# Two-layer attention kernel: maxima, transpose, projection and LayerNorm at other places behind the attention, f and g read in halves

## The chip, the cores and the metric

The kernel runs on one core of a Trainium2 chip. The metric is the device time of one execution in microseconds, the median of several runs. TensorE multiplies matrices, VectorE (DVE), ScalarE (ACT) and GpSimd (POOL) work element by element, SyncE (SP) issues the DMAs. The engines run side by side and are ordered by semaphores only.

## What is computed

The input is x of shape (16, 256, 32, 32): 16 images of 1024 tokens with 256 channels. Layer 0 is a transformer block, layer 1 a single-head attention over 32 channels:

```python
# layer 0, for each image, tokens x channels
q, k, v = split(layer_norm(x) @ w_qkv.T)            # 8 heads of 32
out = softmax(q @ k.T * 32 ** -0.5) @ v @ w_proj.T + b_proj
y = x + out
y = y + relu(layer_norm(y) @ w1.T + b1) @ w2.T + b2 # 256 -> 1024 -> 256
# layer 1, channels x tokens
f, g, h = wf @ y + bf, wg @ y + bg, wh @ y + bh     # 32 channels each
v = wv @ (h @ softmax(f.T @ g).T) + bv
result = v * gamma + y
```

## The kernel before

All data of an image stay in SBUF with channels on the partitions; its 1024 tokens are two chunks of 512 columns. Products are kept near fp32 accuracy by splitting each operand into a high and a low part. `triple` (L531) adds three products for each of two channel tiles, so a result of 128 x 512 is six matmuls. ScalarE makes the high part of an operand, VectorE the low part.

The softmax needs the maximum of each row before the exponentials. TensorE computes scores of one 128-row tile against 512 keys into one of the two PSUM banks of `maxp` (L584), VectorE reduces them to `mx` (L1092). When all are there, `mxc` combines them (L1096), TensorE transposes it (L588), VectorE negates it to `negm` (L1103) and a DMA (L378) places it as a 97th row beside q. The final scores (L617) then come out with the maximum subtracted and ScalarE takes the exponentials (L851). Layer 0 has 64 maximum tiles for each of two groups of four heads, layer 1 has 16.

`maxp` is a ring of two banks. Maxima, transposes ("turn"), the means and variances of LayerNorm ("mean", "var"), the projection ("proj") and q, k of group 0 all pass through it, in the order that `loop_segments` (L117 on) writes out by hand. A use may start once VectorE has read the one two places before. `ring` (L562 on TensorE, and a like function on VectorE) issues a segment or a part of it. The other PSUM pairs (`lin`) hold jobs: values ("vals0", "vals1"), the hidden layer ("up0_0" to "up1_3", "down0", "down1"), f, g, q1, h, k1; a job may start once the job three places before it is read.

Each engine has its own instruction list and runs it strictly in order. For each image: 32 steps of attention of layer 0, in which TensorE also computes maxima (of group 1, then those of group 0 of the next image) and the projection of chunk 0; then the stretch that the change touches: values of the next image, the last maxima of group 0 and their transpose, up0_0 to up0_3, the projection of chunk 1, mean and variance of chunk 1, down0, up1_0 to up1_3, down1, f and g and q1, the maxima of layer 1 with h and k1 between them, and the attention of layer 1 (L759, L762).

What hangs together in that stretch: the first LayerNorm chunk ends with `norm_scale` (L1156), `norm_hi` on ScalarE (L808) and `norm_lo` on VectorE (L1164), which up0_0 needs. The last heads are divided by their sums: `sums_copy` (L858), `den_recip` on ScalarE (L866, L868), three `quotient` steps on VectorE (L1179, L1182, L1186), `quot_split` on ScalarE (L875), `quotient_lo` (L1191); the projection (L535 into `maxp`) needs them. Its readout is L1128, GpSimd adds the two tiles for the mean (L450), the mean matmul is L592 and its subtraction L1108, squares on ScalarE (L794), their sum on GpSimd (L456), the variance matmul L596, its take L1113, logarithm and exponential (L800, L802), five `norm_scale` parts (L1145 to L1156). The hidden layer: relu (L931) and high part (L937) on ScalarE, `hidden_lo` (L1197) on VectorE; down is L659. f and g are read by L966 on ScalarE and L1244 on VectorE.

The segment lists around the change:

```python
segments["turn"] = maxima0 + [("turn", 0)] if more else []   # 6 maxima are left
segments["proj"] = [("proj", 1, m) for m in range(CT)]
segments["mean2"] = [("mean", 1, 1)]
segments["var2"] = [("var", 1, 1)]
segments["layer1"] = maxima(2, range(KT))
```

Of the kernel before, what the change touches and what calls it, by code (L numbers as in the profile page):

```python
# [31 lines left out]
F32 = mybir.dt.float32  # L32
# [5 lines left out]
P = 128  # L38
DH = 32
# [28 lines left out]
def attention_layers(nc, x, wqkv, wproj, w1, w2, wfgh, wv, vecs, out):  # L68
# [49 lines left out]
    def loop_segments(more, previous):  # L118
# [51 lines left out]
    with ExitStack() as ctx:  # L170
# [43 lines left out]
        def guess(g, n):  # L214
            return y[:, 0, 0:CH] if g + n == 0 else sq[:, 0, CH:2 * CH]
# [60 lines left out]
        y2_split = sem("y2_split")  # L276
        fg_hi = sem("fg_hi")
# [16 lines left out]
        READ["f"], READ["g"], READ["h"] = (fg_stacked, 1, 2), (fg_stacked, 2, 2), (vals1_ready, 1, 1)  # L294
# [210 lines left out]
        def _(pe):  # L505
# [33 lines left out]
            def projection(name, w, cols, src, chunks=range(NCH)):  # L539

                m = cols.stop - cols.start
                for n in chunks:
                    last = triple(pair(name)[0:m, n, :], w, cols, src, columns(n), range(CT))
                if n == NCH - 1:
                    last.then_inc(job_ready, 1)

# [116 lines left out]
            def image(pl, it):  # L663
# [54 lines left out]
                for n in range(NCH):  # L718
                    pe.wait_ge(y2_split, it * NCH + n + 1)
                    projection("f", wfhg_s, slice(0, 4 * DH), act, [n])  # L720
                    projection("g", wfhg_s, slice(4 * DH, 7 * DH), act, [n])
                    if pl.more:
                        if n == 0:
                            wait_pair(pe, pl, it, "q1")
                        projection("q1", wqkv_s, slice(P, C), nrm, [n])
                pe.wait_ge(fg_stacked, it * 2 + 2)
                for i in range(8):
                    ring(pl, it, "layer1", i, 8)
                    if i == 3:
# [6 lines left out]
                    if pl.more and i < 7 and i != 3:  # L736
                        if i == 0:
                            wait_pair(pe, pl, it, "k1")
                        part = i if i < 3 else i - 1
                        n = part // 3  # L740
                        last = triple(pair("k1")[:, n, :], wqkv_s, slice(C + P, 2 * C), nrm, columns(n), range(CT),
                                      range(part % 3 * 2, part % 3 * 2 + 2))
                        if part == 5:
                            last.then_inc(job_ready, 1)
# [40 lines left out]
        def _(sc):  # L785
# [153 lines left out]
            def image(pl, it):  # L939
# [6 lines left out]
                sums_copy(it, 1, 1)  # L946
                norm_hi(pl, it, 1, 0)
                den_recip(it, 1, 1)
                if pl.more:
                    vals_evac(pl, it, 0)  # L950
                    vals_evac(pl, it, 1)
# [12 lines left out]
                for i, (name, dst) in enumerate((("f", f_stack), ("g", g_stack))):  # L964
                    sc.wait_ge(job_ready, job_done(pl, it, name))
                    nc.scalar.activation(dst[0:3 * DH], pair(name)[0:3 * DH], ACT.Identity,  # L966
                                         bias=vec[0:3 * DH, V_BF + i:V_BF + i + 1]).then_inc(fg_hi, 1)
# [31 lines left out]
        def _(ve):  # L999
# [207 lines left out]
            def image(pl, it):  # L1207
# [19 lines left out]
                hidden_lo(it, 3)  # L1227
                ring(pl, it, "mean2")
# [12 lines left out]
                for i, (name, dst, row, col) in enumerate((("f", f_stack, 1, V_BF), ("g", g_stack, 2, V_BG))):  # L1241
                    ve.wait_ge(fg_hi, it * 2 + i + 1)
                    rows = slice(row * DH, row * DH + DH)
                    V.scalar_tensor_tensor(out=dst[rows], in0=pair(name)[rows].rearrange("p a b -> p (a b)"),  # L1244
                                           scalar=vec[rows, col:col + 1], in1=dst[rows].bitcast(F32),
                                           op0=ALU.add, op1=ALU.subtract).then_inc(fg_stacked, 1)
# [66 lines left out]
```

## Time and profile before

| | |
|---|---|
| median of 3 runs | 4424.14 us (4420.39 to 4428.01) |
| profiled execution | 4417.35 us, span 4415.6 us |
| TensorE busy | 4088.9 us, 93% |
| VectorE busy | 2576.6 us, 58% |
| ScalarE busy | 2032.1 us, 46% |
| GpSimd busy | 413.6 us, 9% |
| granted TensorE clock, mean | 0.951 of 2.4 GHz |

Times in the rows are microseconds from the start of the span; a duration beside a count covers the merged instructions together. In square brackets stands how long the engine sat idle before, and which instruction of which engine ended that. Starts of consecutive matmuls are closer than their durations, since they are pipelined.

### The profile page before, as it was taken

To read this page: it belongs to the slowest core of one execution; us is meant where nothing else is said; L and a number is where in the kernel's file an instruction comes from. 1 tells how busy PE (TensorE), PEld (TensorE's weight loads), DVE (VectorE), ACT (ScalarE), POOL (GpSimd) and SP (SyncE) were. 2 spreads that over 40 slices of the span, in tenths; PEclk is the share of its full clock that TensorE was granted. 3 is DMA by queue.
4 is the path that set the end of the run, shared out by engine and by line. 5 is a ranking of instruction groups with operands and counts; after the bars stand their busy time and mean duration, and the time that the engine had idled before them with its cause. 6 is when DMAs were issued, how large, how long until landed. Compare 5 with 4: busy or idle time off the path is not lost.

```text
span 4415.6 us, 49189 instructions
## 1 busy us (share of the span) xinstructions
PE 4088.9 (93%) x19892; PEld 2109.5 (48%) x19892; DVE 2576.6 (58%) x3698; ACT 2032.1 (46%) x2321; POOL 413.6 (9%) x330
## 2 busy tenths in 40 slices
PE   4998999999999998999999999999999989999997
PEld 3345463454635445464454635446354454634534
DVE  2764656656566564656646566565665647566544
ACT  1253544545454453544535454454544545445453
POOL 2100101001010100101001010010101001010000
PEclk9799999999999999998989999899999999999998
DMA  2111101111020111101111011111201111011100
GB/s 79 38 30 41 46 20 39 30 46 41 27 57 23 39 29 41 46 20 39 30 41 46 20 41 27 48 39 32 55 20 39 30 41 46 20 39 30 33 16 10
DMA packets 55186, 158.41 MB, mean 36 GB/s; under 512 B 14800, under 2 KB 17584, under 8 KB 54960
## 3 DMA queue, kind: packets, MB, share of 16 engines
q1 hardware_dynamic: 54960, 155.26, 13.3%
q8 instruction: 158, 2.59, 0.3%
q14 instruction: 68, 0.56, 0.0%
HBM read 36.91 MB, written 16.78 MB: 12 GB/s over the span
## 4 chain that ended last, share of the span: by engine, by line
PE 74%; DVE 15%; ACT 6%; issue 2%; DMA 1%; POOL 1%; SPq 0%; ACTq 0%; POOLq 0%; DVEq 0%
PE maxp L584 16%; PE lin L636 11%; PE lin L640 11%; PE lin L535 11%; PE lin L617 8%; DVE mx L1092 7%; PE maxp L535 4%; PE lin L659 4%; PE lin L759 3%; PE lin L552 2%; DVE xc L1108 2%; ACT pr L851 2%; PE maxp L596 1%; PE maxp L592 1%; ACT pr L931 1%
## 5 line engine op out<-in xcount | busy, mean ns | idle before, releaser
L1092 DVE TENSOR_REDUCE mx<-maxp 128x1 f32<-128x512 f32 x2304 | 1540.5, 687 | 927.0 <-PE maxp L584 911.3
L851 ACT ACTIVATE pr<-lin 128x1024 f32<-128x1024 f32 x1152 | 1146.0, 1021 | 1189.1 <-PE lin L617 1185.8
L584 PE MATMUL maxp<-ks,qs 96*128 96x512 f32 x2304 | 1068.8, 481 | 101.3 <-DVE mx L1092 34.1
L584 PEld LDWEIGHTS maxp<-ks,qs 96*128 96x128 f32 x2304 | 444.0, 197 | 1056.7 <-DVE mx L1092 903.6
L617 PE MATMUL lin<-qs,ks 97*128 97x512 f32 x2304 | 797.3, 436 | 44.2 <-DMA qs<-negm 41.8
L617 PEld LDWEIGHTS lin<-qs,ks 97*128 97x128 f32 x2304 | 440.8, 199 | 326.2 <-issue 170.2
L636 PE MATMUL lin<-pr,vals 128*32 128x512 f32 x4096 | 559.1, 618 | 2.8 <-ACT pr L851 1.2
L640 PE MATMUL lin<-pr,ones 128*32 128x512 f32 x4096 | 549.7, 609 | 0.0
L535 PE MATMUL lin<-act,w_s 128*128 128x512 f32 x1536 | 375.7, 399 | 19.1 <-DVE act L1164 19.1
L659 PE MATMUL lin<-ks,w_s 128*128 128x512 f32 x1024 | 334.0, 407 | 0.0
L535 PEld LDWEIGHTS lin<-act,w_s 128*128 128x128 f32 x1536 | 289.0, 190 | 92.4 <-DVE act L1164 22.6
L1197 DVE TENSOR_TENSOR qs<-pr,ks 128x1024 fp32r<-128x1024 f32 x128 | 156.6, 1223 | 260.0 <-ACT ks L937 260.0
L931 ACT ACTIVATE pr<-lin,bias 128x512 f32<-128x512 f32 x256 | 162.0, 684 | 220.6 <-PE lin L535 220.6
L659 PEld LDWEIGHTS lin<-ks,w_s 128*128 128x128 f32 x1024 | 193.1, 189 | 57.8 <-issue 11.5
L450 POOL TENSOR_TENSOR sq<-y 128x512 f32<-128x512 f32 x32 | 40.9, 1278 | 1834.7 <-DVE y L1128 1834.7
L659 PE MATMUL lin<-qs,w_s 128*128 128x512 f32 x512 | 202.4, 395 | 0.0
L450 POOL TENSOR_TENSOR sq<-xc 128x512 f32<-128x512 f32 x32 | 41.0, 1280 | 1392.5 <-DVE sq L1076 1273.0
L759 PE MATMUL lin<-pr,vals 128*32 128x512 f32 x512 | 162.4, 718 | 6.0 <-ACT pr L851 4.2
L640 PEld LDWEIGHTS lin<-pr,ones 128*32 128x32 f32 x4096 | 89.8, 109 | 161.9 <-issue 161.9
L762 PE MATMUL lin<-pr,ones 128*32 128x512 f32 x512 | 162.2, 718 | 0.0
L636 PEld LDWEIGHTS lin<-pr,vals 128*32 128x32 f32 x4096 | 82.2, 109 | 165.7 <-issue 116.5
L937 ACT CAST ks<-pr 128x1024 fp32r<-128x1024 f32 x128 | 134.3, 1049 | 4.1
(119 smaller groups left out, 3303.8 us busy)
## 6 DMA issues: line engine op xcount, KB each, us to landing
qs<-xc SPq DMA_DIRECT2D x192, 128.0 KB, 2.3
ks<-y SPq DMA_DIRECT2D x192, 128.0 KB, 2.4
qs<-act SPq DMA_DIRECT2D x192, 128.0 KB, 2.3
ks<-act SPq DMA_DIRECT2D x192, 128.0 KB, 2.3
xc<-in_x SPq DMA_DIRECT2D x16, 1024.0 KB, 4.9
xin<-in_x SPq DMA_DIRECT2D x16, 1024.0 KB, 7.0
out_y<-y SPq DMA_DIRECT2D x32, 512.0 KB, 2.8
xc<-in_w SPq DMA_DIRECT2D x2, 512.0 KB, 4.8
```

What stands on the lines that cost most here:

```text
L535: last = pe.matmul(dst, w[:, a, t, cols], src[:, b, t, tok], start=i == 0, stop=i == len(products) - 1)
L584: last = pe.matmul(bank, q[:, t * P:t * P + P], k[:, columns(n)], start=True, stop=True)
L617: last = pe.matmul(lin[:, idx % 2, i, :], k[0:NEG + 1, kt * P:kt * P + P], q[0:NEG + 1, columns(n)], start=True, stop=True)
L636: pe.matmul(att_o[j * DH:j * DH + DH, :], vals[:, kt, (G * g + j) * DH:(G * g + j + 1) * DH], pr[:, (idx + j // 2) % 4, j % 2, :], start=k ...
L640: last = pe.matmul(att_d[j * DH:j * DH + DH, :], ones[:, :], pr[:, (idx + j // 2) % 4, j % 2, :], start=kt == 0, stop=kt == KT - 1)
L659: last = pe.matmul(pair(name)[:, m, :], w2_s[:, a, k, m * P:m * P + P], b[:, k, :], start=k == 0 and i == 0, stop=k == HT - 1 and i == 2)
L759: pe.matmul(att_o[n * DH:n * DH + DH, :], vals1[:, k, :], pr[:, idx % 4, n, :], start=k == 0, stop=k == KT - 1)
L762: last = pe.matmul(att_o[2 * DH + n * DH:3 * DH + n * DH, :], ones[:, :], pr[:, idx % 4, n, :], start=k == 0, stop=k == KT - 1)
L851: nc.scalar.activation(pr[:, idx % 4, :, :], lin[:, idx % 2, :, :], ACT.Exp, scale=scale).then_inc(exp_done, 1)
L931: nc.scalar.activation(hid32[:, e, :], pair(f"up{n}_{j}")[:, e, :], ACT.Relu, bias=bias[:, B_FFN + 2 * j + e:B_FFN + 2 * j + e + 1]).then_ ...
L1092: V.tensor_reduce(mx[:, n, item:item + 1], bank, AX.X, ALU.max).then_inc(ring_read, 1)
L1197: V.tensor_tensor(hid_lo[:, 2 * j:2 * j + 2, :], pr[:, j, :, :], hid_hi[:, 2 * j:2 * j + 2, :].bitcast(F32), ALU.subtract).then_inc(hid_sp ...
```

## The change

The order of work is changed at two places, and nothing in what is computed.

Behind the attention of layer 0: the six last maxima of group 0 come in pairs behind values 0, values 1 and up0_0, without their transpose; the projection of chunk 1 directly behind the third pair; then up0_1, mean, up0_2, transpose, up0_3, and the variance inside down0 behind its first of eight blocks instead of its third. On ScalarE `den_recip` moves ahead of `norm_hi`, `quot_split` ahead of the second read of the values, and the square ahead of the third relu; its guess lies in another buffer. On VectorE the three quotient steps move ahead of `norm_lo`.

Before layer 1: f and g are read in halves of 512 columns by ScalarE and VectorE (four instructions each instead of two). When the first halves are stacked, the four maxima of the first four tiles against the first chunk are computed, two before g of chunk 1 and two behind it; the other 12 come in six parts of two, with h behind the first and a third of a chunk of k1 behind each.

```diff
-        segments["turn"] = maxima0 + [("turn", 0)] if more else []
+        segments["rest"] = maxima0 if more else []
         segments["proj"] = [("proj", 1, m) for m in range(CT)]
         segments["mean2"] = [("mean", 1, 1)]
+        segments["turn"] = [("turn", 0)] if more else []
         segments["var2"] = [("var", 1, 1)]
-        segments["layer1"] = maxima(2, range(KT))
+        segments["layer1 first"] = [("max", 2, t, 0) for t in range(KT // 2)]
+        segments["layer1"] = [("max", 2, t, 1) for t in range(KT // 2)] + maxima(2, range(KT // 2, KT))
...
         def guess(g, n):
-            return y[:, 0, 0:CH] if g + n == 0 else sq[:, 0, CH:2 * CH]
+            return {(0, 0): y[:, 0, 0:CH], (1, 1): y[:, 0, CH:2 * CH]}.get((g, n), sq[:, 0, CH:2 * CH])
...
@@ TensorE, hidden_down @@
-                    if k == 3:
+                    if k == 1:
                         beside()
...
@@ TensorE, behind the attention @@
                     values(0)
-                    ring(pl, it, "turn", 0, 4)
+                    ring(pl, it, "rest", 0, 3)
                     values(1)
-                    ring(pl, it, "turn", 1, 4)
+                    ring(pl, it, "rest", 1, 3)
                 pe.wait_ge(sums_copied, it * 4 + 4)
                 pe.wait_ge(norm_split[1], it * NCH + 1)
                 up(0, 0)
-                ring(pl, it, "turn", 2, 4)
+                ring(pl, it, "rest", 2, 3)
+                ring(pl, it, "proj")
                 up(0, 1)
-                ring(pl, it, "turn", 3, 4)
+                ring(pl, it, "mean2")
                 up(0, 2)
-                ring(pl, it, "proj")
+                ring(pl, it, "turn")
                 up(0, 3)
-                ring(pl, it, "mean2")
...
@@ TensorE, f and g @@
-                for n in range(NCH):
-                    pe.wait_ge(y2_split, it * NCH + n + 1)
-                    projection("f", wfhg_s, slice(0, 4 * DH), act, [n])
-                    projection("g", wfhg_s, slice(4 * DH, 7 * DH), act, [n])
...
-                pe.wait_ge(fg_stacked, it * 2 + 2)
-                for i in range(8):
-                    ring(pl, it, "layer1", i, 8)
-                    if i == 3:
...
+                pe.wait_ge(y2_split, it * NCH + NCH)
+                projection("f", wfhg_s, slice(0, 4 * DH), act, [1])
+                pe.wait_ge(fg_stacked, it * 4 + 2)
+                ring(pl, it, "layer1 first", 0, 2)
+                projection("g", wfhg_s, slice(4 * DH, 7 * DH), act, [1])
+                ring(pl, it, "layer1 first", 1, 2)
...
+                if pl.more:
+                    projection("q1", wqkv_s, slice(P, C), nrm, [1])
+                pe.wait_ge(fg_stacked, it * 4 + 4)
+                for i in range(6):
+                    ring(pl, it, "layer1", i, 6)
+                    if i == 0:
...
@@ ScalarE, behind the attention @@
                 sums_copy(it, 1, 1)
+                den_recip(it, 1, 1)
                 norm_hi(pl, it, 1, 0)
-                den_recip(it, 1, 1)
                 if pl.more:
                     vals_evac(pl, it, 0)
+                quot_split(it, 1, 1)
+                if pl.more:
                     vals_evac(pl, it, 1)
                 hidden(pl, it, 0)
-                quot_split(it, 1, 1)
                 hidden(pl, it, 1)
+                norm_square(pl, it, 1, 1)
                 hidden(pl, it, 2)
                 hidden(pl, it, 3)
-                norm_square(pl, it, 1, 1)
...
@@ VectorE, behind the attention @@
-                ring(pl, it, "turn", 0, 4)
-                norm_lo(pl, it, 1, 0)
-                ring(pl, it, "turn", 1, 4)
+                ring(pl, it, "rest", 0, 3)
                 for part in range(3):
                     quotient(it, 1, 1, part)
-                ring(pl, it, "turn", 2, 4)
+                norm_lo(pl, it, 1, 0)
+                ring(pl, it, "rest", 1, 3)
+                quotient_lo(it, 1, 1)
+                ring(pl, it, "rest", 2, 3)
+                ring(pl, it, "proj")
                 hidden_lo(it, 0)
-                ring(pl, it, "turn", 3, 4)
-                quotient_lo(it, 1, 1)
+                ring(pl, it, "mean2")
                 hidden_lo(it, 1)
+                ring(pl, it, "turn")
                 hidden_lo(it, 2)
-                ring(pl, it, "proj")
                 hidden_lo(it, 3)
-                ring(pl, it, "mean2")
                 ring(pl, it, "var2")
...
@@ VectorE, f and g @@
+                for n in range(NCH):
+                    for i, (name, dst, row, col) in enumerate((("f", f_stack, 1, V_BF), ("g", g_stack, 2, V_BG))):
+                        ve.wait_ge(fg_hi, it * 4 + n * 2 + i + 1)
...
+                    if n == 0:
+                        ring(pl, it, "layer1 first")
                 ring(pl, it, "layer1")
```

## Rows read from the trace of the kernel before

**Rows 1.** The page's first line, the whole program
```profile
span 4415.6 us, 49189 instructions
```

**Rows 2.** Windows: stretch and length, busy time (instructions) per engine, PEclk, DMA share, GB/s
```profile
1490.70:1756.60 265.90, 251.09 (x1242) 129.26 (x1240) 159.92 (x229) 126.89 (x145) 25.40 (x20) 0.97 0.14 36
1756.60:2026.70 270.10, 255.35 (x1240) 131.38 (x1240) 160.09 (x229) 126.93 (x145) 25.39 (x20) 0.94 0.14 36
423.30:4164.00 3740.70, 3533.04 (x17347) 1818.19 (x17347) 2239.46 (x3206) 1776.34 (x2030) 355.51 (x280) 0.96 0.14 36
```

**Rows 3.** Waits of TensorE: for whom, us in total, times, longest
```profile
PE maxp L588 <- DVE mxc L1096: 36.7, 33, 1.3
PE maxp L592 <- POOL sq L450: 35.9, 17, 21.9
PE maxp L596 <- POOL sq L456: 35.6, 18, 11.6
...
PE maxp L584 <- DVE ks L1244: 19.3, 16, 2.5
PE lin L535 <- DVE act L1164: 19.1, 17, 3.4
```

**Rows 4.** Timeline of TensorE behind the attention: start, duration, instruction, idle before
```profile
1657.55 0.64 PE L584 MATMUL maxp<-ks,qs 96*128 96x512 f32 x2
...
1665.59 0.27 PE L588 MATMUL maxp<-ident,mxc 128*32 128x128 f32 x1 [1.12 <-DVE mxc L1096]
...
1675.11 1.10 PE L592 MATMUL maxp<-sq,avg 128*128 128x512 f32 x2 [0.88 <-POOL sq L450]
...
1690.69 11.41 PE L535 MATMUL lin<-act,w_s 128*128 128x512 f32 x48 [0.98 <-DVE act L1164]
```

**Rows 5.** Windows of a stretch at low clock and of one with four waits
```profile
1761.60:1771.80 10.20, 10.13 (x35) 3.37 (x34) 6.92 (x11) 3.80 (x4) 0.00 (x0) 0.50 0.00 0
1664.50:1690.70 26.20, 22.01 (x90) 16.41 (x90) 13.24 (x20) 10.08 (x13) 2.53 (x2) 1.00 0.01 2
```

**Rows 6.** Timeline of GpSimd behind the attention
```profile
1673.69 1.27 POOL L450 TENSOR_TENSOR sq<-y 128x512 f32<-128x512 f32 x1 [32.84 <-DVE y L1128]
```

**Rows 7.** Timeline of VectorE behind the attention
```profile
1659.19 0.68 DVE L1179 TENSOR_TENSOR sq<-sq 128x512 f32<-128x512 f32 x1
1659.91 0.69 DVE L1182 SCALAR_TENSOR_TENSOR sq<-sq 128x512 f32<-128x512 f32 x1
...
1661.24 1.29 DVE L1092 TENSOR_REDUCE mx<-maxp 128x1 f32<-128x512 f32 x2
...
1682.77 0.69 DVE L1113 TENSOR_SCALAR sq<-maxp 128x512 f32<-128x512 f32 x1 [3.71 <-PE maxp L596]
...
1689.41 1.23 DVE L1164 TENSOR_TENSOR act<-xc,act 128x1024 fp32r<-128x1024 f32 x1 [1.11 <-ACT act L808]
```

**Rows 8.** Timeline of ScalarE behind the attention
```profile
1654.18 0.63 ACT L868 ACTIVATE sq<-sq 128x512 f32<-128x512 f32 x1
...
1661.01 1.27 ACT L931 ACTIVATE pr<-lin,bias 128x512 f32<-128x512 f32 x2 [2.25 <-PE lin L535]
```

**Rows 9.** Timeline of TensorE from f and g to h
```profile
1713.10 2.96 PE L535 MATMUL lin<-act,wfhg_s 128*128 128x512 f32 x12
...
1722.72 0.74 PE L584 MATMUL maxp<-ks,qs 96*128 96x512 f32 x2 [1.12 <-DVE ks L1244]
...
1727.63 1.97 PE L733 MATMUL lin<-ident,sq 32*128 32x32 f32 x16
```

**Rows 10.** Timeline of VectorE from the low half of y to the combined maxima
```profile
1715.82 1.23 DVE L1255 TENSOR_TENSOR act<-y,act 128x1024 fp32r<-128x1024 f32 x1 [1.11 <-ACT act L879]
1720.01 1.28 DVE L1244 SCALAR_TENSOR_TENSOR qs<-lin,vec,qs 32x1024 fp32r<-32x1024 f32 x1 [2.97 <-ACT qs L966]
...
1723.27 5.16 DVE L1092 TENSOR_REDUCE mx<-maxp 128x1 f32<-128x512 f32 x8 [0.60 <-PE maxp L584]
...
1736.20 0.17 DVE L1096 TENSOR_TENSOR mxc<-mx 128x8 f32<-128x8 f32 x1
```

**Rows 11.** Timeline of TensorE, first up of the last image
```profile
4298.44 11.39 PE L535 MATMUL lin<-act,w_s 128*128 128x512 f32 x36 [3.43 <-DVE act L1164]
```

More of the change, by code:

```diff
@@ L545, in projection @@
                     last.then_inc(job_ready, 1)
+                elif name in ("f", "g"):
+                    last.then_inc(fg_half, 1)
             def keys_first(dst, src, k, w):
@@ L717, in image, with k1_part @@
                 wait_pair(pe, pl, it, "g")
-                for n in range(NCH):
-                    pe.wait_ge(y2_split, it * NCH + n + 1)
-                    projection("f", wfhg_s, slice(0, 4 * DH), act, [n])
-                    projection("g", wfhg_s, slice(4 * DH, 7 * DH), act, [n])
[L722 to L725, printed above, removed]
-                pe.wait_ge(fg_stacked, it * 2 + 2)
-                for i in range(8):
-                    ring(pl, it, "layer1", i, 8)
-                    if i == 3:
+                pe.wait_ge(y2_split, it * NCH + 1)
+                projection("f", wfhg_s, slice(0, 4 * DH), act, [0])
+                projection("g", wfhg_s, slice(4 * DH, 7 * DH), act, [0])
+                if pl.more:
+                    wait_pair(pe, pl, it, "q1")
+                    projection("q1", wqkv_s, slice(P, C), nrm, [0])
+                pe.wait_ge(y2_split, it * NCH + NCH)
[4 more added lines that the diff above has]
+                ring(pl, it, "layer1 first", 1, 2)
+                def k1_part(part):
+                    n = part // 3
+                    last = triple(pair("k1")[:, n, :], wqkv_s, slice(C + P, 2 * C), nrm, columns(n), range(CT),
+                                  range(part % 3 * 2, part % 3 * 2 + 2))
+                    if part == 5:
+                        last.then_inc(job_ready, 1)
+                if pl.more:
[4 more added lines that the diff above has]
+                    if i == 0:
                         pe.wait_ge(h_copied, it + 1)
@@ L735, in image @@
                         last.then_inc(job_ready, 1)
-                    if pl.more and i < 7 and i != 3:
-                        if i == 0:
+                        if pl.more:
                             wait_pair(pe, pl, it, "k1")
[L739 to L744, printed above, removed]
+                    if pl.more:
+                        k1_part(i)
                 ring(pl, it, "turn1")
@@ L946, in image @@
                 sums_copy(it, 1, 1)
+                den_recip(it, 1, 1)
                 norm_hi(pl, it, 1, 0)
[L948 removed]
                 if pl.more:
                     vals_evac(pl, it, 0)
+                quot_split(it, 1, 1)
+                if pl.more:
                     vals_evac(pl, it, 1)
                 hidden(pl, it, 0)
[L953 removed]
                 hidden(pl, it, 1)
+                norm_square(pl, it, 1, 1)
                 hidden(pl, it, 2)
                 hidden(pl, it, 3)
[L957 removed]
                 norm_guess(pl, it, 1, 1)
@@ L963, in image @@
                 y2_split_hi(it, 1)
[L964 to L967, printed above, removed]
+                for n in range(NCH):
+                    for i, (name, dst) in enumerate((("f", f_stack), ("g", g_stack))):
+                        if n == 0:
+                            sc.wait_ge(fg_half, it * 2 + i + 1)
+                        else:
+                            sc.wait_ge(job_ready, job_done(pl, it, name))
+                        nc.scalar.activation(dst[0:3 * DH, columns(n)], pair(name)[0:3 * DH, n, :], ACT.Identity,
+                                             bias=vec[0:3 * DH, V_BF + i:V_BF + i + 1]).then_inc(fg_hi, 1)
                 nc.scalar.copy(h_rows.rearrange("p (a b) -> p a b", b=CH), pair("f")[NEG:P]).then_inc(h_copied, 1)
@@ L1238, in image @@
                 y2_split_lo(it, 1)
[L1241 to L1246, printed above, removed]
+                for n in range(NCH):
+                    for i, (name, dst, row, col) in enumerate((("f", f_stack, 1, V_BF), ("g", g_stack, 2, V_BG))):
+                        ve.wait_ge(fg_hi, it * 4 + n * 2 + i + 1)
+                        rows = slice(row * DH, row * DH + DH)
+                        V.scalar_tensor_tensor(out=dst[rows, columns(n)], in0=pair(name)[rows, n, :],
+                                               scalar=vec[rows, col:col + 1], in1=dst[rows, columns(n)].bitcast(F32),
+                                               op0=ALU.add, op1=ALU.subtract).then_inc(fg_stacked, 1)
+                    if n == 0:
+                        ring(pl, it, "layer1 first")
                 ring(pl, it, "layer1")
```

3 lines of the change are left out of this document (2 added, 1 removed).

## Prediction

> **What bounds the kernel.** I read the page first, then TensorE's waits, then one image as a timeline of TensorE, VectorE, ScalarE and GpSimd, and last the granted clock of short stretches. The span is 4415.6 us [rows 1], and in each of the 16 images TensorE is the engine that is nearly always busy: it computes for some 251 to 255 us of 266 to 270 us [rows 2]. So a wait of TensorE lengthens the image by itself, and an instruction moved on another engine is worth what it does to such a wait. The waits of TensorE that this change can reach are five, each about once per image [rows 3]: for the last maximum before its transpose (1.11 us a time, 15 of the 33 of them before the transpose that is moved), for GpSimd's sum before "mean2" (0.88), for its sum before "var2" (1.24), for the low half of the second LayerNorm before the second "up" (0.98), and for the stacked g before layer 1 (1.12). The sums of the two GpSimd rows hold the start of the program too, where there is nothing to cover them; the single values are those of the image shown [rows 4]. Two further waits stand at the end of layer 1 (transpose, then the DMA that places the maxima) and stay as they are.
>
> The image shown runs from 1490.7 to 1756.6 us, 265.9 us; its neighbour takes 270.1 us with the same work [rows 2]. The difference is the clock: 0.97 against 0.94 granted. Right after the start of the neighbour TensorE is granted 0.50, that is 1.2 instead of 2.4 GHz, for 10.2 us, while it is busy throughout [rows 5]. From the end of image 0 to the end of image 14 are 3740.7 us for 14 periods, 267.2 us each [rows 2] (ends by the last matmul of layer 1); three of the 14 are like the neighbour.
>
> **Between attention and down0: the removed waits.** Before, the order on TensorE is values, maxima, up0_0, maxima, up0_1, maximum and transpose, up0_2, projection, up0_3, mean2, down0 with var2 after three of its eight blocks. Each of transpose, mean2 and var2 stands too close behind what it needs: 1.12, 0.88 and 1.24 us, and up1_0 waits 0.98 us for the norm that starts with var2 [rows 3, 4]. These are 4.22 us per image. In the new order the projection comes right after up0_0 and the last maxima, and a whole "up" (12 matmuls at 0.24 us, from 48 in 11.41 us [rows 4], 2.8 us) stands between projection and mean2, and another one between mean2 and the transpose. Transpose: the last maximum is long read, wait gone. mean2: two readouts of the projection, of which only the last lies behind its end (0.7 us), then GpSimd's 1.27 us [rows 6], 2.0 to 2.3 us with handovers, under the 2.8 us: gone, with 0.5 us to spare. If that cover were missing it would cost up to the old 0.88 us. var2: squares are summed some 4 us before its new place after the first block of down0, gone. The second norm: from the take of var2 to the end of the low half VectorE, ScalarE and VectorE need 1682.77 to 1690.64, 7.87 us [rows 7]. The new var2 is taken behind hidden_lo of the fourth "up", by my count at 1679.5, so the low half ends at 1687.3, and TensorE reaches up1_0 at 1688.4: gone, with 1 us to spare. hidden_lo of the third and fourth "up" are finished well before the blocks that read them.
>
> **Between attention and down0: the added waits.** VectorE now computes the three quotient steps (0.69 us each, a start every 0.72 us by the like chain of the same engine [rows 7]) ahead of the low half of the first norm, and takes two maxima before them, where it took one. up0_0 needs that low half. VectorE: two maxima from 1654.9 to 1656.1 (a pair takes 1.29 us [rows 7]), three quotient steps to 1658.2, low half of 1.23 us to 1659.4. ScalarE does not end last: its logarithm and exponential for the quotient (the exponential ended at 1654.8 [rows 8]) move 1 us ahead, the cast of the norm 1.3 us back, both before 1656. TensorE has values and four maxima up to 1658.24 (the second pair starts at 1657.55, before it one maximum more at 0.23 us, and 0.47 us for the pair [rows 4]), and then waits until 1659.4. That is a new wait of 1.2 us in each image. Behind the waiting up0_0 stand the third pair of maxima and the projection. The second added wait: the projection follows immediately on a pair of maxima and uses the same two banks of the ring. It must wait until VectorE has read the first of the pair, 0.69 us after a matmul of 0.40 us, while TensorE has issued 0.47 us: 0.6 to 0.75 us. The heads themselves are stacked in time (quotient at 1658.3, its cast 0.7 us later, its low part behind two maxima at 1661.2, against 1662.7 for the projection). Sum: 4.22 - 1.2 - 0.7 = 2.3 us gained per image. Bounds: 1.3 (another 1.0 us of hidden chain late, the size of the old norm wait) and 3.0 (the new bank wait not there).
>
> **Queues.** SyncE's DMA of the maxima of group 0 waits for the transpose, so it goes out about 7 us later; it is needed by the next image only. Behind it on that queue stand the loads, which wait for the second norm anyway. GpSimd has nothing behind its two sums. All of these: 0.
>
> **Layer 1.** Before: f and g of chunk 0, q1, f and g of chunk 1, q1 from 1713.10, then the wait of 1.12 us until 1722.72 [rows 9], then 16 maxima which VectorE reads one after the other. The first 8 reductions take 5.16 us, 0.645 each; from 1723.27 to the combination at 1736.20 all 16 take 12.9 us, of which 10.3 are reductions and 2.6 gaps, most of it around the sixteen tiny matmuls of h (1.97 us) [rows 9, 10]. So this stretch is VectorE's. The change takes 4 of the 16 reductions out of it, into the time when TensorE computes g of chunk 1 and q1. Step by step from 1713.10: f and g of chunk 0 are issued at +2.8. Their readout on ScalarE comes behind the cast of y and on VectorE behind y's low half, which ends at 1717.05, +3.95 [rows 10]; each half costs 0.69 us at most on VectorE (128x512, as in [rows 7], against 1.28 for the whole [rows 10]) and 0.64 on ScalarE (two of that size in 1.27 us [rows 8]). So both halves are stacked at +5.2, and TensorE arrives at +5.6: no wait. Two maxima, g, two maxima, q1 end at +9.4 (8.5 as before and four maxima at 0.23). VectorE has read the four maxima at +9.1, and only then the halves of chunk 1, which are queued behind them: +10.4. So the wait of TensorE moves and hardly shrinks, 1.0 instead of 1.12 us; behind it stand 12 maxima, h and k1. From +10.9 the 12 reductions take 7.7 us and the gap at h 1.5 us: combination at +20.1, before at 1736.20, +23.1. Gain 3.0 us. The additional readout time (two more instructions of about 0.1 us excess on each engine) is inside these numbers.
>
> Against this stands that h now follows directly on the wait, and TensorE may be granted 0.50 sooner, while the k1 matmuls are still to do: a part of two maxima and two k1 matmuls would take 4 x 0.46 = 1.8 us (twice the 0.23) instead of VectorE's 1.29, for two or three parts. That takes back 0.8 to 1.2 us, but the old time held some of it too. I take 2.4 us, with 1.5 and 3.2 as bounds.
>
> **Sum.** 15 images with a next one: 2.3 + 2.4 = 4.7 us each, 70.5 us. In the last image there are no values and no maxima of a next image to cover; up0_0 already waits 3.43 us [rows 11] and would wait 1.9 us more, against 3.1 us of the mean2, var2 and norm waits removed and about 3 us in layer 1: 4 us. Together 74.5 us. The profiled execution took 4417.35 us, 6.8 us under the median of the three runs, 4424.14; it would come to 4343, the median to 4350.
>
> **The rivals.**
> A. *The new phase falls on the long clock pattern in every image.* The half rate is granted or not by short stretches; the new waits shift where they fall. Three of the 14 periods are at 270 us now. All of them there: 270.1 - 267.2 = 2.9 us x 15 = 44 us, giving 4394. For it: the wait before h is in the same place as the old one and followed by lighter work. Against: it is 3 us less light work.
> B. *The phase falls well*, all images like the one of 265.9 us or with less half rate behind layer 1: 1.3 x 15 = 20 us less, 4330. With the half-clock stretches of layer 1 shortened too, down to 4305.
> C. *The covers are short.* mean2 or the second norm still come late and the moved reductions free nothing because f and g of chunk 1 are queued behind them: what stays is 1.3 us and 1.5 us, 2.8 x 15 + 1 = 43 us, 4381.
> D. *Slower: the clock falls in the dense stretch after the attention.* The trace shows that a wait of 0.9 to 1.2 us amid dense matmuls leaves the grant at 1.00 (26.2 us with four such waits [rows 5]). But the short wait at the start of the next image is followed by 10.2 us at 0.50. If the new 1.2 us wait and the 0.7 us bank wait, 4 us apart, did this each time, the dense work at half rate would lose 0.5 us per us. The gain of 4.7 us is used up from 9.4 us of half rate per image on; with one such stretch of 10.2 us for each of the two waits the loss is 10.2 us and the result (10.2 - 4.7) x 15 = 83 us above the median of before, 4507. This would have to happen in the densest part of the kernel.
> The Trainium skill, "TensorE: Matmul & The Clock Gate", section "A second HAM failure mode: psum-queue depth-cycling", describes that short idle times between groups of matmuls which cycle through PSUM banks make the clock swing between its two levels. By that rule D is what would happen, 4507; by the rows of the four waits in [rows 5] it is not.
> E. *The change does nothing measurable*: the waits only change place (1.12 in layer 1 to 1.0, 4.22 to 1.9 and further waits behind them that no row shows), 4415 to 4433.
>
> **How the numbers follow.** Forecast 0.55, range of its own 4330 to 4372 (the bounds of both terms together, 2.8 and 6.2 us per image, would give 4378 and 4327). A 0.14, B 0.13, C 0.09, D 0.04, E 0.05. From 4315 to 4400 lie the forecast, A, C and most of B. A measurement of this kernel can tell 0.2%, about 9 us, from no change, so faster means below 4415: forecast, A, B and C, 0.91; within, E 0.05; slower, D 0.04.
>
> **What the profile after would show.** Waits: L588 for the maxima's combination once per image (end of layer 1), not twice; no wait of the mean and var matmuls on GpSimd beyond those of the program's start; a new wait of "lin<-act,w_s" for act of about 1.2 us at up0_0; one of the projection for VectorE's maxima, 0.7 us; the wait at layer 1 for ks still there with 1.0 us. From the first f matmul to the combination of the maxima 20 us instead of 23. Period near 262.5 us. Wrong would be: a PEclk of 0.50 between 5 and 40 us after the attention (D); mean2 or var2 still waiting (C); a wait above 2 us before up0_0, which would mean that ScalarE or the quotient chain is longer than I count; a VectorE stretch in layer 1 that still spans 12 us.

## The result and the profile after

The changed kernel takes 4352.4 us (median of 4 runs, 4351.2 to 4353.0) against 4422.3 us (4419.1 to 4428.0): ratio 0.984, 95% interval 0.982 to 0.986, 70 us less. The forecast was 4350. The span of the profiled execution is 4350.6 us, 65.0 us under the 4415.6 of [rows 1].

Waits of TensorE after, same columns as [rows 3]; L593 is the transpose, L597 mean, L601 var, "lin L538" the hidden layer, "maxp L538" the projection and q, k, L589 the maxima:

```profile
PE lin L622 <- DMA qs<-negm: 43.0, 18, 2.6
PE maxp L589 <- DVE mx L1111: 33.8, 52, 2.7
PE maxp L597 <- POOL sq L453: 28.7, 17, 22.1
PE lin L538 <- DVE act L1183: 22.5, 16, 5.9
PE maxp L589 <- DVE ks L1264: 22.3, 16, 2.7
...
PE maxp L601 <- POOL sq L459: 15.6, 2, 11.6
...
PE maxp L593 <- DVE mxc L1115: 11.7, 18, 1.1
...
PE maxp L538 <- DVE mx L1111: 8.3, 15, 0.6
```

The transpose of group 0 waits no more: 18 waits are left of 33. The variance waits only at the start of the program (2 times). "lin L538" had been the wait before the second half of the hidden layer and is now another one, of 1.11 us before up0_0. The bank wait of the projection is new, 0.55 us in 15 images. The mean's wait fell from 0.88 to (28.7 - 22.1) / 16 = 0.41 us, it did not go. The wait for g before layer 1 grew from 1.12 to 1.31 us.

TensorE behind the attention in an image of the changed kernel (start, duration, instruction, idle before), for [rows 4]:

```profile
1641.12 0.64 PE L589 MATMUL maxp<-ks,qs 96*128 96x512 f32 x2
1642.87 3.02 PE L538 MATMUL lin<-act,w_s 128*128 128x512 f32 x12 [1.11 <-DVE act L1183]
1645.73 0.63 PE L589 MATMUL maxp<-ks,qs 96*128 96x512 f32 x2
1646.91 3.06 PE L538 MATMUL maxp<-act,wproj_s 128*128 128x512 f32 x12 [0.55 <-DVE mx L1111]
1649.80 2.97 PE L538 MATMUL lin<-act,w_s 128*128 128x512 f32 x12
1653.17 1.10 PE L597 MATMUL maxp<-sq,avg 128*128 128x512 f32 x2 [0.40 <-POOL sq L453]
...
1671.79 11.32 PE L538 MATMUL lin<-act,w_s 128*128 128x512 f32 x48
```

Three waits of together 2.06 us stand where four of 4.22 us stood, and the long row of 48 "up" matmuls begins without one.

VectorE before layer 1 in the same image, for [rows 10]:

```profile
1696.83 1.22 DVE L1277 TENSOR_TENSOR act<-y,act 128x1024 fp32r<-128x1024 f32 x1 [1.11 <-ACT act L893]
1698.08 0.74 DVE L1264 SCALAR_TENSOR_TENSOR qs<-lin,vec,qs 32x512 fp32r<-32x512 f32 x1
1698.86 0.75 DVE L1264 SCALAR_TENSOR_TENSOR ks<-lin,vec,ks 32x512 fp32r<-32x512 f32 x1
1700.19 1.29 DVE L1111 TENSOR_REDUCE mx<-maxp 128x1 f32<-128x512 f32 x2 [0.59 <-PE maxp L589]
1702.05 1.29 DVE L1111 TENSOR_REDUCE mx<-maxp 128x1 f32<-128x512 f32 x2 [0.57 <-PE maxp L589]
1703.37 0.74 DVE L1264 SCALAR_TENSOR_TENSOR qs<-lin,vec,qs 32x512 fp32r<-32x512 f32 x1
1704.14 0.75 DVE L1264 SCALAR_TENSOR_TENSOR ks<-lin,vec,ks 32x512 fp32r<-32x512 f32 x1
1705.48 1.29 DVE L1111 TENSOR_REDUCE mx<-maxp 128x1 f32<-128x512 f32 x2 [0.59 <-PE maxp L589]
1708.51 1.29 DVE L1111 TENSOR_REDUCE mx<-maxp 128x1 f32<-128x512 f32 x2 [1.74 <-PE maxp L589]
1710.09 1.29 DVE L1111 TENSOR_REDUCE mx<-maxp 128x1 f32<-128x512 f32 x2 [0.29 <-PE maxp L589]
1711.96 3.88 DVE L1111 TENSOR_REDUCE mx<-maxp 128x1 f32<-128x512 f32 x6 [0.59 <-PE maxp L589]
1715.88 0.17 DVE L1115 TENSOR_TENSOR mxc<-mx 128x8 f32<-128x8 f32 x1
```

The readouts of chunk 1 end at 1704.9, 10.8 us after the first f matmul at 1694.10, and the combination of the maxima stands at 21.8 us, where it stood at 23.1. TensorE's clock in this image (windows, columns as in [rows 2]):

```profile
1708.60:1712.00 3.40, 3.40 (x9) 2.21 (x8) 2.52 (x5) 0.00 (x0) 0.00 (x0) 0.50 0.00 0
1712.00:1718.90 6.90, 3.71 (x13) 1.75 (x12) 6.39 (x10) 1.11 (x1) 0.00 (x0) 0.99 0.00 1
1718.90:1725.70 6.80, 6.54 (x22) 1.99 (x22) 0.26 (x1) 2.96 (x3) 0.00 (x0) 0.50 0.71 163
...
420.70:4100.90 3680.20, 3511.68 (x17347) 1813.74 (x17347) 2247.90 (x3234) 1783.16 (x2058) 369.30 (x280) 0.97 0.14 37
```

The clock is at 1.2 GHz twice around layer 1, for 3.4 and 6.8 us. The last row is the 14 periods from the end of image 0 to that of image 14: 262.9 us each, 4.3 us less than in [rows 2].

To compare kernels I cut each of those 14 periods at four starts of TensorE in the timeline: the last four softmax-sum matmuls of layer 0, the first matmul of up1_0, the first of f, the first scores of layer 1. Mean stage times in us, and in brackets the time at 1.2 GHz within the stage; each row comes from one execution:

| run | attention of layer 0 | to up1_0 | to f | f to scores | layer-1 attention | period |
|---|---|---|---|---|---|---|
| before | 161.5 (5.9) | 39.69 (0) | 22.43 (0) | 26.51 (7.6) | 17.10 (8.0) | 267.20 (21.5) |
| changed | 161.7 (6.6) | 37.46 (0) | 22.30 (0) | 24.99 (4.1) | 16.48 (6.6) | 262.87 (17.3) |
| e1_behind_only | 161.0 (4.9) | 37.46 (0) | 22.31 (0) | 26.43 (7.3) | 16.35 (6.4) | 263.54 (18.5) |
| e2_layer1_only | 161.5 (6.3) | 39.70 (0) | 22.44 (0) | 25.99 (6.7) | 16.42 (6.5) | 266.01 (19.5) |
| e3_mean2_quiet | 161.7 (6.6) | 36.80 (0) | 22.30 (0) | 24.65 (3.1) | 16.61 (6.7) | 262.05 (16.3) |
| e4_norm_lo_first | 161.7 (6.8) | 36.12 (0) | 22.30 (0) | 26.30 (7.2) | 16.42 (6.5) | 262.83 (20.5) |
| e5_halves_early | 161.8 (7.1) | 37.46 (0) | 22.31 (0) | 25.06 (7.1) | 16.31 (6.3) | 262.93 (20.5) |
| e6_all_three | 161.5 (6.1) | 35.45 (0) | 22.31 (0) | 24.41 (4.2) | 16.87 (7.5) | 260.52 (17.8) |
| e7_pad6 | 161.0 (5.1) | 37.46 (0) | 23.70 (0) | 25.65 (6.0) | 16.40 (6.4) | 264.21 (17.6) |
| e8_pad12 | 161.5 (6.3) | 37.46 (0) | 25.10 (0) | 25.26 (5.8) | 16.42 (6.4) | 265.74 (18.5) |
| e9_h_later | 161.1 (5.4) | 37.47 (0) | 22.30 (0) | 25.32 (4.7) | 16.53 (6.8) | 262.66 (16.8) |
| e10_no_early_maxima | 161.5 (6.1) | 37.46 (0) | 22.30 (0) | 26.40 (6.1) | 16.46 (6.6) | 264.07 (18.8) |
| e11_all_three_h_later | 161.0 (5.1) | 35.45 (0) | 22.31 (0) | 24.14 (5.0) | 16.81 (7.4) | 259.70 (17.6) |

Nothing was moved within the two attention stages, so their spread shows what the clock costs there. Layer 1's runs from 16.31 us with 6.3 at 1.2 GHz to 17.10 with 8.0, layer 0's from 161.0 with 4.9 to 161.8 with 7.1: an estimate of some 0.4 us for each us at 1.2 GHz, and the other rows lie near it.

### The profile page after: what moved, and what is told of

It is laid out like the page before. It is cut to its first block, busy times and chain, and to the rows that moved or that the text cites. A ratio compares the mean times of both kernels' runs of the same rounds, so it can differ in the third digit from the quotient of the medians.

```text
span 4350.6 us, 49269 instructions
## 1 busy us (share of the span) xinstructions
PE 4063.8 (93%) x19892; PEld 2103.3 (48%) x19892; DVE 2585.7 (59%) x3730; ACT 2040.0 (47%) x2353; POOL 429.4 (10%) x330
## 4 chain that ended last, share of the span: by engine, by line
PE 78%; DVE 14%; ACT 3%; issue 2%; POOL 1%; DMA 1%; SPq 0%; ACTq 0%; DVEq 0%
PE maxp L589 16%; PE lin L641 12%; PE lin L645 11%; PE lin L538 11%; PE lin L664 8%; PE lin L622 8%; DVE mx L1111 8%; PE maxp L538 4%; PE lin L773 3%; ACT pr L865 2%; PE maxp L597 1%; PE maxp L601 1%; DVE xc L1127 1%; PE lin L557 1%; POOL sq L453 1%
## 5 line engine op out<-in xcount | busy, mean ns | idle before, releaser
L589 PE MATMUL maxp<-ks,qs 96*128 96x512 f32 x2304 | 1054.2, 477 | 99.9 <-DVE mx L1111 33.8
L589 PEld LDWEIGHTS maxp<-ks,qs 96*128 96x128 f32 x2304 | 441.4, 196 | 1041.0 <-DVE mx L1111 882.3
L538 PE MATMUL lin<-act,w_s 128*128 128x512 f32 x1536 | 378.5, 402 | 22.5 <-DVE act L1183 22.5
L538 PEld LDWEIGHTS lin<-act,w_s 128*128 128x128 f32 x1536 | 288.2, 189 | 103.3 <-issue 37.2
L453 POOL TENSOR_TENSOR sq<-y 128x512 f32<-128x512 f32 x32 | 55.7, 1740 | 1741.2 <-DVE y L1147 1741.2
```

What stands on the lines that cost most here:

```text
L538: last = pe.matmul(dst, w[:, a, t, cols], src[:, b, t, tok], start=i == 0, stop=i == len(products) - 1)
L589: last = pe.matmul(bank, q[:, t * P:t * P + P], k[:, columns(n)], start=True, stop=True)
```

## The experiments

The kernel before took 4422.3 us in the comparison above and about 4416 in those of the runs below. So beside the time of each run stands what it saves against the kernel before of its own comparison; the changed kernel saves 70 us. The 95% intervals are some 7 us to either side.

**Each half of the change alone.** The first run has the segments, ScalarE's and VectorE's order behind the attention as changed, and the layer-1 part as before; the second the reverse. The core of the first, against the changed kernel:

```diff
-        segments["layer1 first"] = [("max", 2, t, 0) for t in range(KT // 2)]
-        segments["layer1"] = [("max", 2, t, 1) for t in range(KT // 2)] + maxima(2, range(KT // 2, KT))
+        segments["layer1"] = maxima(2, range(KT))
...
-                for n in range(NCH):
-                    for i, (name, dst) in enumerate((("f", f_stack), ("g", g_stack))):
+                for i, (name, dst) in enumerate((("f", f_stack), ("g", g_stack))):
```

> Only the part behind the attention is changed; f, g and the maxima of layer 1 are as before. Theory S (the stage sum): the stretch from the last sums matmul of the attention to up1_0 is 37.46 us as in the changed kernel (39.69 before), the rest as before, so 15 x 2.2 + 2 = 35 us less than before, 4387 to 4391. Theory P (the clock decides: what a removed wait brings depends on where the stretches at 1.2 GHz then fall, and the period settles on few values): the period does not fall by 2.2 us but lands on a value of its own, with the half-rate time in the other stages moved by more than 1 us per image; 4360 to 4380 or above 4400.

Measured 4361.4 us, ratio to before 0.988 (0.986 to 0.989), 55 us less than the 4416.1 us of the kernel before on that chip. The stage to up1_0 is 37.46 us as expected; it explains 14 x 2.2 us, and the rest came from stages that were not touched: 0.5 us in the attention of layer 0 and 0.75 us in layer 1's, where the time at 1.2 GHz fell by 1.0 and 1.7 us. Theory P is right on the time, S on the stage. That the clock is the reason is argued from these stages; no run holds it fixed.

> Only the part before layer 1 is changed (halves of f and g, four maxima earlier, h behind the first pair). Theory S: f to the first scores of layer 1 takes 25.0 us (26.5 before), everything else as before, so 15 x 1.5 + 2 = 25 us less, about 4398. The forecast's step had 2.4 us, 4384. Theory P: the half-rate time in that stretch and in the layer-1 attention falls by 4 to 5 us per image as in the changed kernel (7.6 to 4.1 and 8.0 to 6.6), which alone is worth 2 us, so about 4390; or it lands elsewhere.

4398.9 us, ratio 0.996 (0.995 to 0.998), 17 us less. The absolute time is what theory S had, but counted from the 4416.1 us of this comparison its 25 us would be 4391. The stage itself gave 0.5 us, not 1.5; 0.7 us came in the layer-1 attention, with 1.5 us less at 1.2 GHz. The two halves together, 55 + 17 = 72 us, make up the whole.

**The mean's wait.** GpSimd's sum for the mean took 2.19 us where I had reckoned with the 1.27 of [rows 6]. While it ran, VectorE did the low half of up0_0, both operands and the result in SBUF. GpSimd and VectorE in the changed kernel:

```profile
1650.83 2.19 POOL L453 TENSOR_TENSOR sq<-y 128x512 f32<-128x512 f32 x1 [26.64 <-DVE y L1147]
```

```profile
1650.00 0.75 DVE L1147 SCALAR_TENSOR_TENSOR y<-maxp,bias,xin 128x512 f32<-128x512 f32 x1 [0.65 <-PE maxp L538]
1650.67 1.21 DVE L1216 TENSOR_TENSOR qs<-pr,ks 128x1024 fp32r<-128x1024 f32 x1
```

```diff
-                hidden_lo(it, 0)
                 ring(pl, it, "mean2")
+                hidden_lo(it, 0)
```

> The changed kernel with one exchange on VectorE: the low half of up0_0 (hidden_lo 0) comes behind the mean subtraction instead of ahead of it. Theory G (GpSimd's sum takes 2.19 us instead of 1.28 because VectorE's SBUF-to-SBUF subtraction runs at the same time): the sum falls to 1.3 us, the 0.40 us wait of the mean matmul goes, 15 x 0.4 = 6 us less, 4346. Theory Q (the sum is slow for another reason, its place or its data): it stays at 2.2 us, the wait stays, time unchanged.

The sum of the same place with VectorE idle, and the mean matmul behind it, which has no idle time left:

```profile
1643.90 1.29 POOL L453 TENSOR_TENSOR sq<-y 128x512 f32<-128x512 f32 x1 [26.64 <-DVE y L1147]
```

```profile
1642.87 2.96 PE L538 MATMUL lin<-act,w_s 128*128 128x512 f32 x12
1645.66 1.02 PE L597 MATMUL maxp<-sq,avg 128*128 128x512 f32 x2
```

Theory G is right: 1.29 us, wait gone. The time is 4339.7 us (4335.1 to 4352.5), ratio to before 0.984 (0.982 to 0.986), 76 us saved: 6 more than the changed kernel, as expected, but the intervals overlap. The four executions have mean granted clocks of 0.960, 0.959, 0.958 and 0.954, the shortest time with the highest: one kernel can differ by 17 us from one execution to the next with its clock. The profiled one took 4337.5 us.

The stage got 0.66 us shorter for a wait of 0.40. So 0.26 us beyond the idle time went with the wait. Most of that shows in the rows: the twelve "up" matmuls start 2.79 us ahead of the mean matmul here, against 3.37 with the wait (1649.80 to 1653.17).

The Trainium skill, "GPSIMD Engine Reference", section "1. Specifications", says that GpSimd's SBUF interfaces are shared with VectorE and contend with VectorE instructions that have two SBUF inputs. The trace agrees: the sum was 0.9 us longer beside such an instruction of 1.21 us.

**The wait before up0_0.**

```diff
+                norm_lo(pl, it, 1, 0)
                 for part in range(3):
                     quotient(it, 1, 1, part)
-                norm_lo(pl, it, 1, 0)
```

> The changed kernel with the low half of the first norm ahead of the three quotient steps on VectorE, as in the kernel before. Theory V (the 1.11 us wait before up0_0 is VectorE's queue order alone): the wait goes, the projection finds its heads stacked and keeps the 0.55 us bank wait; 15 x 1.1 = 17 us less, 4335. Rival R: the quotient then comes too late for the projection, whose wait grows from 0.55 us by as much as the other shrinks; 4350.

4347.2 us, ratio 0.984 (0.983 to 0.986), 69 us saved where the changed kernel saves 70, so none of the 17 us expected on top, and its period is the same within 0.04 us. The waits are as V has it: TensorE goes from the maxima into up0_0 without a wait, and the projection keeps its 0.55 us:

```profile
1636.57 0.63 PE L589 MATMUL maxp<-ks,qs 96*128 96x512 f32 x2
1637.04 2.95 PE L538 MATMUL lin<-act,w_s 128*128 128x512 f32 x12
1639.83 0.63 PE L589 MATMUL maxp<-ks,qs 96*128 96x512 f32 x2
1641.01 3.05 PE L538 MATMUL maxp<-act,wproj_s 128*128 128x512 f32 x12 [0.55 <-DVE mx L1111]
```

The stage is 1.34 us shorter (a wait of 1.11 and, as above, some 0.2 us with it), and the stage from f to the scores, in which no instruction is moved, 1.31 us longer. Its clock in one image, and the 14 periods:

```profile
1700.50:1707.40 6.90, 6.90 (x22) 5.33 (x22) 2.97 (x5) 0.37 (x1) 0.00 (x0) 0.51 0.00 0
...
416.80:4096.40 3679.60, 3526.10 (x17347) 1832.24 (x17347) 2249.41 (x3234) 1783.23 (x2058) 369.38 (x280) 0.96 0.14 37
```

```profile
1699.73 2.90 PE L752 MATMUL lin<-ident,sq 32*128 32x32 f32 x16
```

```profile
1704.25 1.29 DVE L1111 TENSOR_REDUCE mx<-maxp 128x1 f32<-128x512 f32 x2 [3.36 <-PE maxp L589]
```

TensorE is at 1.2 GHz for 6.9 us instead of 3.4 here, and during h and the k1 matmuls: h takes 2.90 us instead of 1.97, and before the fourth pair of maxima VectorE waits 3.36 us instead of 1.74. All 14 periods are 262.8 to 263.0 us. So in this stage the lower clock took back what the order had given; why the clock falls earlier here is not shown.

**The readouts of chunk 1.**

```diff
-                    if n == 0:
-                        ring(pl, it, "layer1 first")
+                    ring(pl, it, "layer1 first", n, 2)
```

> The changed kernel with the readout of the halves of chunk 1 of f and g placed on VectorE between the two pairs of early maxima, not behind both. Theory H (the 1.31 us wait before layer 1 is these two readouts queued behind the maxima): the wait falls under 0.5 us and the stretch from f to the layer-1 scores by about 1 us, 25.0 to 24.0. In time, theory S (stage sum): 15 us less, 4337; theory P (the clock's stretches move with the period): the stage gains, the period does not follow by the same amount.

4350.7 us, ratio 0.985 (0.984 to 0.987), 65 us saved: no gain over the changed kernel. VectorE has the readouts done and goes from the early maxima straight on to the next, and TensorE's wait of 1.31 us is gone; the 0.51 us left in its place is for a bank:

```profile
1699.25 0.74 DVE L1264 SCALAR_TENSOR_TENSOR qs<-lin,vec,qs 32x512 fp32r<-32x512 f32 x1
1700.28 0.75 DVE L1264 SCALAR_TENSOR_TENSOR ks<-lin,vec,ks 32x512 fp32r<-32x512 f32 x1 [0.28 <-ACT ks L985]
1701.06 2.64 DVE L1111 TENSOR_REDUCE mx<-maxp 128x1 f32<-128x512 f32 x4
1705.73 1.29 DVE L1111 TENSOR_REDUCE mx<-maxp 128x1 f32<-128x512 f32 x2 [2.04 <-PE maxp L589]
```

So H is right on the cause of the wait and wrong on the stage: 25.06 us, with 7.1 us of it at 1.2 GHz instead of 4.1. Again the period is 262.9.

**All three together.** The edits of the last three runs in one kernel.

> Mean sum undisturbed, low half of the norm first, halves of chunk 1 early, together. Theory S: 0.66 + 1.34 + 1.0 = 3.0 us per image, 45 us less than the changed kernel, 4307. Theory P: the waits go from the trace, but the period settles near 262.8 or one step lower at 259.4, by what the half-rate stretches add; with 259.4 it is 4300, with 262.8 4350.

4312.8 us (4311.5 to 4318.7), ratio to before 0.977 (0.976 to 0.979), 103 us saved. The period is 260.5 us, 2.35 less than in the changed kernel; the stages touched give 2.6 of it (2.0 to up1_0 and 0.6 in layer 1). Theory S had 3.0 us and 4307 us: 0.65 us per image too much, of which 0.4 in layer 1. Neither value of theory P was met. Two small gains that each vanished alone, 0.0 and -0.1 us of period, and one of 0.8 are 2.35 us together.

**A longer image.** Six matmuls more in the densest stretch, and in a second run (j < 2) twelve.

```diff
             def hidden_up(name, n, j):
+                if n == 1 and j < 1:
+                    triple(pair(name)[:, 0, :], w1_s, slice(0, P), act, columns(n), range(CT))
```

> The changed kernel with six more matmuls (1.4 us at full rate) ahead of up1_0, whose result is overwritten; nothing else. Theory S: each period 1.4 us longer, 264.3, time +22 us, 4374. Theory P: the phase moves, so the period lands elsewhere, most likely near 266.2 (one step above 262.8, +50 us) or with half-rate time changed by over 1 us per image.

4368.1 us, ratio 0.989 (0.988 to 0.991), 48 us saved, 22 less than the changed kernel; period +1.34 us for a stage that is 1.40 us longer.

> The changed kernel with twelve more matmuls (2.8 us at full rate), six ahead of up1_0 and six ahead of up1_1. Theory S: 265.7 per period, +45 us, 4397, and twice the step of the run with six. Theory P: near 266.2 as the run with six, so the second six cost nearly nothing, or a step apart.

4398.6 us, ratio 0.996 (0.995 to 0.998), 17 us saved, 53 less than the changed kernel where S had 45; period +2.87 us for 2.80. Theory S holds for both in the mean period. The strong form of P, that the period settles on few values whatever is done, falls. Single images still differ with their time at 1.2 GHz: with twelve more, ten of the 14 periods are 266.1 to 266.3 us and the others 264.1 to 265.0, and with six they run from 261.6 to 265.6 us with between 10 and 20 us at 1.2 GHz.

**Where h stands.** h goes from behind the first of the last six pairs of maxima to behind the fourth.

```diff
-                    if i == 0:
+                    if i == 3:
                         pe.wait_ge(h_copied, it + 1)
```

> The changed kernel with the sixteen small matmuls of h behind the fourth pair of the last twelve maxima, where the kernel before had its h, instead of behind the first. Theory C (h directly behind the 1.31 us wait is what lowers the clock early and stretches the reductions): the pairs after the wait run without gaps, the stretch at 1.2 GHz starts later, f to the layer-1 scores 24.3 us instead of 25.0. Rival: the gap of 1.7 us that h opens on VectorE is the same wherever it stands, the stage stays within 0.3 us of 25.0, only the half-rate time moves.

4351.1 us, ratio 0.986 (0.984 to 0.988), 65 us saved, no gain over the changed kernel. The stage is 25.3 us, 0.3 longer, not 0.7 shorter; theory C falls, and the rival stands, at the edge of its 0.3 us. The wait for g, 22.3 us in 16 images, is unchanged.

**Without the early maxima.** Halves read as changed, but the four maxima behind both.

```diff
                 pe.wait_ge(fg_stacked, it * 4 + 4)
+                ring(pl, it, "layer1 first")
                 for i in range(6):
```

> The changed kernel with the halves of f and g, but all four early maxima behind the readout of chunk 1 on both engines. Theory M (the moved maxima carry the gain of the layer-1 part): the stage is as long as before, 26.2 to 26.5 us. Theory W (reading in halves alone already takes away the 1.12 us wait, and the moved maxima bring it back as 1.31 us because the readout is queued behind them): wait under 0.3 us, stage 25.0 to 25.5 us, so that the moved maxima are worth under 0.5 us.

4372.3 us, ratio 0.990 (0.989 to 0.991), 44 us saved, 26 less than the changed kernel. TensorE's wait for g is down to 0.16 us, and still the stage is 26.40 us as before the change:

```profile
1706.55 0.73 PE L589 MATMUL maxp<-ks,qs 96*128 96x512 f32 x2 [0.16 <-DVE ks L1262]
1707.83 1.10 PE L589 MATMUL maxp<-ks,qs 96*128 96x512 f32 x2 [0.55 <-DVE mx L1109]
```

```profile
1713.73 1.29 DVE L1109 TENSOR_REDUCE mx<-maxp 128x1 f32<-128x512 f32 x2 [2.79 <-PE maxp L589]
```

The stretch is VectorE's: a wait of TensorE that disappears there returns as a wait for a free bank. Theory M's stage is met and W's is not: reading in halves alone brings 0.1 us, and with the moved maxima the stage is 1.4 us shorter. How much of the 1.4 is the maxima and how much the clock is not separated: this kernel has 2.0 us more at 1.2 GHz in the stage and VectorE waits 2.79 us at h instead of 1.74, and e4_norm_lo_first, with the maxima moved and 7.2 us at 1.2 GHz, takes 26.30 us.

**The fastest version.** The three edits and h behind the fourth pair.

> Mean sum undisturbed, low half of the norm first, halves of chunk 1 early, and h behind the fourth pair. Stage sum: as the run with all three, 260.5 us per period, minus 0 to 0.7 us: 4302 to 4313. If h's place only moves the stretches at 1.2 GHz, within 5 us of 4313.

4300.9 us (4297.6 to 4302.1), ratio to before 0.974 (0.972 to 0.976), 115 us saved: 2.6% faster than the kernel before, where the change brought 1.6%. It is 12 us better than with h at its place, more than the 5 us for which the move would only shift the clock's stretches, though the same move did nothing on the changed kernel. Of the 0.82 us per period, 0.27 lie in the stage that was edited and 0.5 in the attention of layer 0, with 1.0 us less at 1.2 GHz. Its periods repeat in threes, 261.5, 259.1 and 257.6 us, with 24, 17 and 10 us at 1.2 GHz.

## Why the prediction was right

The time was right to 2 us and its main term too, but one step failed, one term was too large and one was left out, and the last two came out against each other. The 2 us are in part luck: from one profiled execution to the other the time fell by 65 us where 74.5 were forecast (to 4352.4, not 4343). The 4350 starts from a median that lay 6.8 us above the profiled execution, and that made up for most of the difference.

- **Behind the attention: 2.3 us per image forecast, 2.23 measured** (39.69 to 37.46). The wait before up0_0 was forecast at 1.2 and is 1.11, the bank wait of the projection at 0.7 and is 0.55. The waits of transpose, var2 and the second norm are gone. In idle time that is 4.22 - 2.06 = 2.16 us.
- **mean2: the step "gone, with 0.5 us to spare" failed.** 0.41 us is left. The step took GpSimd's 1.27 us from a place where VectorE was idle. e3_mean2_quiet shows the cause: VectorE's subtraction at the same time makes it 2.19 us.
- **Layer 1: 2.4 us forecast with a lower bound of 1.5, measured 1.52 in the mean of the stage** (26.51 to 24.99); this term was mis-sized. Its working had 3.0 us from the positions, combination at +20.1, and took 0.6 off for the clock. In the image shown the combination stands at +21.8, 1.3 us gained. Readouts of 0.75 us started every 0.78 us put the first of the last 12 maxima 0.5 us later than counted, with a wait of 1.31 instead of 1.0 us. VectorE's gap at h is 1.74 instead of 1.5 us, and the gaps of 0.29 and 0.59 us within the stretch at 1.2 GHz are 0.9 us where 0.6 net had been set aside. Even the 1.52 is not the order's alone: with the layer-1 part by itself (e2_layer1_only) the stage is 0.53 us shorter, with 6.7 us at 1.2 GHz instead of 4.1. Right is that TensorE's wait stays and that a shorter one alone is no gain (e10_no_early_maxima).
- **The clock: not in the sum.** Apart from the 0.6 us in layer 1 the sum took the mix of before. It changed by 4.1 us less at 1.2 GHz per period. The layer-1 attention, where nothing was moved, became 0.62 us shorter with 1.4 us less of it, and the attention of layer 0 0.19 us longer with 0.7 us more, in line with the 0.4 us for each us above; most of the rest lies in the layer-1 stage and is part of its 1.52. With 0.13 us from up1_0 to f, the terms are 2.23 + 1.52 + 0.62 + 0.13 - 0.19 = 4.3 us per period against 4.7 forecast. The last image brought 1.9 us instead of 4.
- **The rivals.** A did not happen: the changed kernel has none of the periods of 270 us, ten of 14 lie at 262.5 to 262.8 us. B has its sign, less time at 1.2 GHz, but not its size: outside layer 1's stage it brought 0.4 us per period, not 1.3. C is partly true: mean2 waits, which the forecast had named as a sign of being wrong, but by 0.41 us only; 2.23 us are gained there where C left 1.3, and the moved maxima do free time. E is refuted by the 70 us. D is refuted: from the attention to f the granted clock stayed at 1.00 in all 14 periods, with both new waits in it. In these periods time at 1.2 GHz stands only from f on and in the attention that follows (only the last image has 6.8 us behind its attention, before and after alike). What the Trainium skill, "TensorE: Matmul & The Clock Gate", section "A second HAM failure mode: psum-queue depth-cycling", says of short idle times between groups that cycle through banks is not seen in this stretch.

What stays open is by what rule the clock falls in layer 1. The stages show that it takes back a gain at times (e4_norm_lo_first, e5_halves_early: 3.2 us more at 1.2 GHz per period each) and adds to it at others (e1_behind_only), and that lengthening the image does not have the same effect (both pads). They don't show how to steer it, and periods from one execution each leave room for differences like those of e3_mean2_quiet.

## What to carry to other kernels

Count a saved wait from the engine that owns the stretch: where VectorE's queue is full, moving its work out can bring time, and removing TensorE's wait there brought none. When a step is moved beside other work, look at which engines then run together, and take its duration from a place where they did too. Where TensorE's clock changes within an image, measure small edits together as well as alone, since an edit of 1 us can vanish alone and count in company.

## What had not been expected of the hardware

- GpSimd's addition of 128x512 takes 1.29 us with VectorE idle and 2.19 us beside a VectorE subtraction of 128x1024 with all operands in SBUF.
- Three kernels with different waits (the changed one, e4_norm_lo_first, e5_halves_early) have nearly the same period, 262.8 to 262.9 us, and in the last two nearly every image has it to 0.1 us, with 17.3 us at 1.2 GHz in the first and 20.5 in the others.
- A wait of TensorE amid dense matmuls cost its idle time and about a quarter of a microsecond more: 0.66 us of stage for 0.40, and 1.34 for 1.11.
- A half-rate stretch costs by where it falls: in the reductions of layer 1 VectorE hides a part of it (3.4 us at 1.2 GHz went with 0.88 us of gaps in the image shown); over h and k1, as in e4_norm_lo_first, 3.0 us more of it go with 1.3 us more for the stage.
